# Half-width weight tiles in a Mamba-2 block's intra-chunk product, with later weight loads and a new engine order

## The chip, the cores and the metric

The kernel runs on the eight NeuronCores of one Trainium2 chip. Each core takes 2 of the 16 sequences and all weights; the cores exchange nothing. The metric is the device time in microseconds (us) of the slowest core.

## The reference

The input x is 16 sequences of 512 tokens with 256 features, float32. Two sublayers follow each other, each with a layer norm before and after it:

```
x = x + layernorm(attn(layernorm(x)))        # attn(u) = u + mamba2(u)
x = x + layernorm(ffn(layernorm(x)))

mamba2(u):
  z, xBC, dt = split(u @ in_proj_w.T)        # 512, 768 and 8 columns
  xBC = silu(conv of 4 taps along the tokens + bias)
  xs, B, C = split(xBC)                      # 8 heads of 64; state of 128
  dt  = softplus(dt + dt_bias);  dA = exp(-exp(A_log) * dt)
  S_t = dA_t * S_(t-1) + (dt_t * xs_t) B_t   # a recurrence over tokens
  y_t = S_t C_t + D * xs_t
  y   = rmsnorm(y * silu(z)) * norm_w
  return y @ out_proj_w.T

ffn(v): gelu(v @ ternary(W1).T + b1) @ ternary(W2).T + b2
  # ternary(W): each weight becomes -1, 0 or 1 times one scale per matrix
```

## The kernel before, in words

A core's two sequences are eight tiles of 128 tokens (t = 0 to 7), and the recurrence is computed in chunks of one tile. Within a chunk the output is a product of a masked and decayed 128 x 128 matrix R per head with the chunk's x ("intra"); what comes from earlier chunks goes through the state S ("inter", "state").

Every step of an engine is a small function (`conv_in`, `taps`, `softplus`, `decay`, `mix`, `intra`, ...), and one list, `ORDER`, of pairs of a name and an index, sets for all engines together in which order they run: `run` walks the list and calls the steps that belong to its engine. An engine runs its own steps strictly in this order and waits on semaphores inside each. A pair whose function does nothing for that index (as "inter", 0) costs nothing.

What the steps around the change do:

- Loads. SP issues x tiles 0 and 1, w_dt, w_x in two halves, w_z, x tiles 2 and 3, then w1, w_out and w2 (L495 to L505, through `load`, L490), and afterwards runs the "store" steps. One "x tile" here is 256 tokens. ACT issues four small loads.
- Start. DVE's "ln1" and "u" normalize x (L712, L719, L730), POOL's "ln1 pow" raises to the power -1/2 (L542), PE's "uT" transposes (L1230), ACT's "uT hi" copies the transposed tile as its high part (L1060), DVE's "uT lo" takes the rest (L736). ACT splits w_dt (L1032), w_x and w_z (L1041) and w_out (L1045) into high parts, POOL's "w lo" (L579) makes the low parts; products are done in parts to keep float32 precision. "mask" (L549 to L559) fills two constant rows on POOL. "a log" (L1050) is ACT's first exponential. "warm" on PE (L1465) are products of constants.
- Convolution. PE's "conv in" makes twelve channel groups (six for each sequence; L1267, L1285), ACT's "tap0" and "tap1" (L1071, L1081) and DVE's "taps" (L753) apply the four taps, POOL's "add tap1" (L599) adds one of them, ACT's "silu" (L1087) ends a group. `conv_ps` counts the groups that PE has finished. PE's "z" (L1302) and ACT's "z silu" make the gate.
- Softplus. PE's "dt in" (L1248) and "dt" (L1256, transposes of 16 rows) bring dt; DVE's "softplus" is a chain of 16 small steps on 128 x 64 values (L768 to L794), with ACT's "softplus exp" between.
- Decays. "step decay", PE's "sums" and "head sums", DVE's "split sums" and PE's "diff" (L1335) lead to ACT's "decay" (L1137), which writes R; DVE's "mix" (L877) multiplies R by the masked product of B and C; PE's "intra" (L1377) multiplies R with x into the bank pY, and DVE's "y" and "gate" (L886, L894) read it.
- FFN weights. ACT's "abs sum" (L1055) sums the magnitudes of w1 and of w2, PE's "abs sums" (L1341) adds them over the partitions, DVE's "w1" and "w2" (L837 to L845) make the ternary weights. POOL's "wout scale" (L587) multiplies w_out by norm_w.
- Tables. ACT has one table of functions loaded at a time. `use` (L1026) puts a table load into ACT's own list wherever a step needs another table than the step before it in `ORDER`: one for exp and ln, one for silu, one for gelu.
- FFN. "u2T", "up" (L1425), "gelu", "hidden hi/lo", "down" (L1454), with statistics and powers between.

Of the kernel before, what the change touches and what calls it, by code (L numbers as in the profile page):

```python
# [8 lines left out]
ALU = mybir.AluOpType  # L9
# [21 lines left out]
SP_STEPS = 16  # L31
# [6 lines left out]
    ("a log", 0), ("wdt hi", 0), ("uT hi", 0), ("tap1", 10), ("w hi", 0), ("uT hi", 1), ("tap1", 11),  # L38
    ("ln1 pow", 0), ("ln1 pow", 1), ("w hi", 1), ("w hi", 2), ("warm", 0), ("x state", 7), ("w lo", 0),
    ("scale state", 7), ("scale state", 0), ("scale state", 3), ("w lo", 1), ("tap0", 0), ("tap1", 0), ("tap0", 1),  # L40
# [78 lines left out]
def build(nc, x, w_dt, w_x, w_z, w_out, w1, w2, cols, rows, b2, out):  # L119
# [30 lines left out]
    with ExitStack() as ctx:  # L150
# [337 lines left out]
        def _(sy):  # L488
            def load(dst, src, done):
                sy.dma_start(dst, src).then_inc(done, 16)  # L490
# [3 lines left out]

            load_x(0)  # L495
            load_x(1)
            load(wdt_f[:], w_dt, w_ld["wdt"])
            load(wx_f[:, 0:3], w_x[:, 0:3], w_ld["wx0"])
            load(wx_f[:, 3:6], w_x[:, 3:6], w_ld["wx1"])
            load(wz_f[:], w_z, w_ld["wz"])  # L500
# [1013 lines left out]
```

## Time and profile before

| | us |
|---|---|
| median of three runs | 151.03 (150.67 to 152.75) |
| the profiled execution | 151.22 |
| its span, first to last instruction, slowest core | 149.4 |
| spans of the eight cores | 147.2 to 149.4 |

The profile shows one execution on its slowest core. PE is TensorE's products, PEld its weight loads (they overlap PE), DVE is VectorE, ACT ScalarE, POOL GpSimd, SP SyncE; SPq is the queue of SP's transfers. Times in the rows are from the start of the span. The ends of matmuls are modelled, so the start-to-start distance of products says more than their length.

| busy, share of the span | |
|---|---|
| PE | 129.1 us, 86% |
| PEld | 109.1 us, 73% |
| DVE | 117.4 us, 79% |
| ACT | 105.4 us, 71% |
| POOL | 99.8 us, 67% |

### The profile page before, as it was taken

Reading aid. Unit: us, or ns where it says so; the run is one execution under the profiler, and the core shown is the slowest. Engines: PE = TensorE matmul, PEld = TensorE weight load, DVE = VectorE, ACT = ScalarE, POOL = GpSimd, SP = SyncE. Lnnn points to the kernel's source line nnn. Section 1 sums busy time; section 2 is a strip of 40 time slices with the busy share of each in tenths; the row PEclk is TensorE's granted clock in tenths of the full one; section 3 lists DMA queues with packets and bytes.
Section 4 is the critical chain, followed back from the end, with each engine's and each line's share of the span. In section 5 each row is a group of like instructions: output and inputs, shape, how many; then the busy total and the mean of one; then the engine's idle time right before and its main releaser. Section 6 shows DMA issues by size and latency. Waiting matters only on the chain.

```text
span 149.4 us, 2739 instructions; the slowest of 8 cores (147.2 to 149.4 us)
## 1 busy us (share of the span) xinstructions
PE 129.1 (86%) x825; PEld 109.1 (73%) x825; DVE 117.4 (79%) x257; ACT 105.4 (71%) x200; POOL 99.8 (67%) x129
## 2 busy tenths in 40 slices
PE   0877999999775899999999999999999999699730
PEld 0646858676564678776897898798999999598720
DVE  0354598898987999999798999999978888455952
ACT  2115999999989689899975555873957965946600
POOL 8216995699069279799999999669655767626010
PEclk9999999999999699999999999999999999999998
DMA  2899930000000000000000000000000020200202
GB/s 54 193 275 328 323 156 22 0 2 0 2 2 0 0 0 4 0 0 0 4 0 0 2 7 0 0 0 0 4 0 0 0 75 2 70 0 7 70 0 70
DMA packets 3554, 6.25 MB, mean 42 GB/s; under 512 B 722, under 2 KB 2772, under 8 KB 3284
## 3 DMA queue, kind: packets, MB, share of 16 engines
q1 hardware_dynamic: 3248, 6.04, 12.7%
q8 instruction: 7, 0.11, 0.3%
q10 hardware_dynamic: 292, 0.04, 0.3%
q14 instruction: 7, 0.06, 0.1%
HBM read 5.03 MB, written 1.05 MB: 41 GB/s over the span
## 4 chain that ended last, share of the span: by engine, by line
PE 51%; ACT 16%; issue 12%; DMA 8%; POOL 4%; DVE 4%; SPq 1%; POOLq 1%; DVEq 0%; ACTq 0%
PE pY L1377 9%; DMA wz_f<-w_z 8%; PE pZ L1403 8%; PE pC L1425 6%; PE pT L1230 5%; PE pC L1454 4%; PE pE L1386 4%; PE pG L1366 4%; ACT L1026 3%; ACT xbc L1081 3%; PE pZ L1302 3%; PE pE L1335 3%; ACT acc L1071 3%; PE pC L1267 2%; ACT xbc L1087 2%
## 5 line engine op out<-in xcount | busy, mean ns | idle before, releaser
L1209 ACT ACTIVATE w_f<-pC,colp 128x256 f32<-128x256 f32 x32 | 13.2, 470 | 8.5 <-PE pC L1425 7.1
L753 DVE SCALAR_TENSOR_TENSOR acc<-pC,colp,acc 128x510 f32<-128x510 f32 (+2 forms) x24 | 16.5, 739 | 0.6 <-ACT acc L1071 0.4
L1425 PE MATMUL pC<-wz_hi,w_t 128*128 128x256 f32 x64 | 16.6, 296 | 0.1
L1377 PEld LDWEIGHTS pY<-xtok,R 128*128 128x128 f32 x128 | 15.2, 192 | 1.6 <-issue 1.2
L1425 PE MATMUL pC<-wz_lo,w_t 128*128 128x256 f32 x64 | 15.8, 282 | 0.0
L1377 PE MATMUL pY<-xtok,R 128*128 128x64 f32 x128 | 15.3, 272 | 0.0
L1026 ACT ACT_TABLE_LOAD x10 | 12.8, 1283 | 2.8 <-issue 2.6
L1454 PE MATMUL pC<-w_t,uTh 128*128 128x256 f32 x56 | 13.4, 280 | 0.0
L1454 PE MATMUL pC<-w_t,uTl 128*128 128x256 f32 x56 | 13.3, 278 | 0.0
L1137 ACT ACTIVATE R<-pE 128x512 f32<-128x512 f32 x16 | 9.6, 598 | 5.0 <-PE pE L1335 4.8
L1425 PEld LDWEIGHTS pC<-wz_hi,w_t 128*128 128x128 f32 x64 | 12.2, 190 | 1.2 <-issue 0.7
L599 POOL TENSOR_TENSOR acc<-acc,xbc 128x511 f32<-128x511 f32 x10 | 12.6, 1283 | 0.0
L1425 PEld LDWEIGHTS pC<-wz_lo,w_t 128*128 128x128 f32 x64 | 12.2, 191 | 0.2 <-issue 0.2
L542 POOL TENSOR_TENSOR rsf<-vef,mhalf 128x2 f32<-128x2 f32 x4 | 3.0, 750 | 13.4 <-DVE vef L719 13.4
L970 DVE TENSOR_TENSOR uTl<-w_f,uTh 128x512 fp32r<-128x512 f32 x10 | 8.3, 833 | 3.6 <-ACT uTh L1218 3.5
L658 POOL TENSOR_TENSOR wx_f<-wx_f 128x512 f32<-128x512 f32 x6 | 9.7, 1611 | 2.1 <-DVE wx_f L869 2.1
L877 DVE SCALAR_TENSOR_TENSOR R<-R,bg 128x1024 f32<-128x1024 f32 x8 | 10.0, 1248 | 1.0 <-ACT R L1137 0.8
L644 POOL TENSOR_TENSOR wx_f<-xtok,rowp 128x512 f32<-128x512 f32 x8 | 9.1, 1139 | 2.5 <-ACT xtok L1148 2.5
L1454 PEld LDWEIGHTS pC<-w_t,uTh 128*128 128x128 f32 x56 | 10.5, 188 | 0.2 <-POOL uTl L684 0.2
L1454 PEld LDWEIGHTS pC<-w_t,uTl 128*128 128x128 f32 x56 | 10.5, 188 | 0.1
L1267 PE MATMUL pC<-uTh,wx_hi 128*128 128x512 f32 (+1 forms) x28 | 10.4, 385 | 0.1
L684 POOL TENSOR_TENSOR uTl<-w_f,uTh 128x512 fp32r<-128x512 f32 x6 | 7.7, 1291 | 3.6 <-ACT uTh L1218 3.6
(196 smaller groups left out, 434.7 us busy)
## 6 DMA issues: line engine op xcount, KB each, us to landing
w_f<-w SPq DMA_DIRECT2D x2, 1024.0 KB, 15.8
X<-x SPq DMA_DIRECT2D x4, 256.0 KB, 10.2
out<-acc SPq DMA_DIRECT2D x8, 128.0 KB, 1.7
wx_f<-w_x SPq DMA_DIRECT2D x2, 384.0 KB, 9.9
wz_f<-w_z SPq DMA_DIRECT2D x1, 512.0 KB, 11.8
wout_f<-w_out SPq DMA_DIRECT2D x1, 512.0 KB, 15.4
b2f<-b ACTq DMA_DIRECT2D x2, 1.0 KB
colp<-cols ACTq DMA_DIRECT2D x1, 26.5 KB, 3.3
```

What stands on the lines that cost most here:

```text
L599: nc.gpsimd.tensor_tensor(acc[q % RING][:, 1:L], acc[q % RING][:, 1:L], xbc[q // CH][:, q % CH, 1:L], ALU.add).then_inc(tap1_added, 1)
L658: nc.gpsimd.tensor_tensor(xd[t % J][:], t1[:], xd[t % J][:], ALU.add).then_inc(yx_ready, 1)
L753: nc.vector.scalar_tensor_tensor(acc[q % RING][:, tap:L], conv_bank(q)[:, 0:L - tap], colp[:, w:w + 1], acc[q % RING][:, tap:L], ALU.mult, ...
L877: nc.vector.scalar_tensor_tensor(Rt, Rt, F32_MAX, bg[t % J][:, 1, :].unsqueeze(1).to_broadcast([P, NH, P]), ALU.min, ALU.mult).then_inc(mi ...
L1026: nc.scalar.preload_act_table_set(table)
L1137: nc.scalar.activation(R[:, t % TB, 4 * k:4 * k + 4, :], pE[:].rearrange("p (h t) -> p h t", h=4), ACT.Exp).then_inc(exp_half, 1)
L1209: nc.scalar.activation(hf[q % 2][:, c, :], pF[q % 2][:, c * HALF:(c + 1) * HALF], ACT.Gelu, bias=colp[:, m:m + 1]).then_inc(gelu_ready, 1)
L1267: nc.tensor.matmul(conv_bank(q)[:, half], wx_hi[:, m, c, :], part[:, c, cols], start=first, stop=False)
L1377: last = nc.tensor.matmul(pY[:, cols], R[:, t % TB, h, :], xtok[t % XTOKS][:, cols], start=True, stop=True)
L1403: last = nc.tensor.matmul(pP[:, j * DM:(j + 1) * DM], part[t % J][:, c, :], w[:, c, :], start=(c, k) == (0, 0), stop=(c, k) == (KI - 1, 2))
L1425: last = nc.tensor.matmul(pF[q % 2][:, c2 * HALF:(c2 + 1) * HALF], w1_t[:, c, m * P:(m + 1) * P], part[n % 2][:, c, :], start=(c, k) == (0 ...
L1454: last = nc.tensor.matmul(f_out(n, j), part[:, c, j * P:(j + 1) * P], w2_t[:, c, :], start=False, stop=(c, j) in last_of_bank and part is hl)
```

## The change

Five edits. First, "intra" loads R in two halves of 64 columns, each of which writes its own half of the partitions of pY: twice as many products, each with half the weights. Second, w_dt is loaded after w_z instead of ahead of w_x. Third, SP waits until four convolution groups are done (`conv_ps` is 4) before it issues w1, w_out and w2. Fourth, the softplus chain has 15 steps: its copy and its addition of the bias become one step, the wait for the warm products moves to the second step, and "softplus exp" waits for two steps instead of three. Fifth, `ORDER` is another list.

```
-SP_STEPS = 16
+SP_STEPS = 15
...
             load_x(1)
-            load(wdt_f[:], w_dt, w_ld["wdt"])
             load(wx_f[:, 0:3], w_x[:, 0:3], w_ld["wx0"])
             load(wx_f[:, 3:6], w_x[:, 3:6], w_ld["wx1"])
             load(wz_f[:], w_z, w_ld["wz"])
+            load(wdt_f[:], w_dt, w_ld["wdt"])
             load_x(2)
             load_x(3)
+            sy.wait_ge(conv_ps, 4)
             load(w1_f[:], w1, w_ld["w1"])
...
                 if n == 0:
                     dve.wait_ge(dt_ps, B)
+                    dve.wait_ge(w_ld["rows"], 16)
+                    op = nc.vector.tensor_tensor(rc, dt_ps_v[:, :, 0, :],
+                                                 rowp[:, DTB].unsqueeze(1).to_broadcast([P, T, NH]), ALU.add)
+                elif n == 1:
                     dve.wait_ge(warm_ps, WARMS)
-                    op = nc.vector.tensor_copy(rc, dt_ps_v[:, :, 0, :])
-                elif n == 1:
                     op = nc.vector.tensor_tensor(v, dt_ps_v[:, :, 1, :], rc, ALU.add)
                 elif n == 2:
-                    dve.wait_ge(w_ld["rows"], 16)
-                    op = nc.vector.tensor_tensor(v, v, rowp[:, DTB].unsqueeze(1).to_broadcast([P, T, NH]), ALU.add)
-                elif n == 3:
                     dve.wait_ge(sp_exp, 1)
...
                 for h in range(NH):
                     cols = slice(h * HD, (h + 1) * HD)
-                    last = nc.tensor.matmul(pY[:, cols], R[:, t % TB, h, :], xtok[t % XTOKS][:, cols],
-                                            start=True, stop=True)
+                    for half in (slice(0, P // 2), slice(P // 2, P)):
+                        last = nc.tensor.matmul(pY[half, cols], R[:, t % TB, h, half], xtok[t % XTOKS][:, cols],
+                                                start=True, stop=True)
```

The order of each engine's steps, where the prediction speaks of it (steps that do nothing for their index are left out):

```
ACT before: a log, wdt hi, uT hi 0, w hi 0, uT hi 1, w hi 1, w hi 2, tap0 0, tap1 0, tap0 1, tap1 1, tap0 2, tap1 2,
  tap1 3, z silu 0, uT hi 2, tap0 3, dt copy 0, abs sum 0, uT hi 3, wout hi, tap1 4, tap1 5, dt copy 1, z silu 1,
  tap0 4, tap0 5, softplus exp, z silu 2, silu 0, silu 1, silu 2, silu 3, z silu 3, tap1 6, silu 4, silu 5, tap1 7,
  z silu 4, tap0 6, log dt, tap0 7, x token 0, sum exps, x token 1, abs sum 1, diff lhs 0, tap1 8, decay 0, ...
ACT after: uT hi 0, a log, w hi 0, uT hi 1, w hi 1, wdt hi, w hi 2, tap0 0, tap1 0, tap0 1, tap0 2, tap1 1, tap1 2,
  z silu 0, uT hi 2, tap0 3, dt copy 0, tap1 3, z silu 1, uT hi 3, abs sum 0, tap0 4, silu 0, dt copy 1, tap1 4,
  tap1 5, tap0 5, softplus exp, z silu 2, wout hi, silu 1, silu 2, silu 3, z silu 3, tap1 6, tap0 6, tap0 7,
  z silu 4, log dt, tap1 7, sum exps, x token 0, silu 4, z silu 5, abs sum 1, diff lhs 0, silu 5, decay 0, ...
DVE before: ln1 0, u 0, ln1 1, uT lo 0, u 1, uT lo 1, ln1 2, ln1 3, u 2, taps 0, uT lo 2, u 3, b2, uT lo 3, taps 1,
  softplus 0 to 2, taps 2, softplus 3 to 15, step decay, dt floor, w1, taps 3, split sums 0, dt decay,
  split sums 1, w2, mix 0, new state 0, taps 4, inter decay 1, y 0, scale state 1, mix 1, ...
DVE after: ln1 0, u 0, ln1 1, uT lo 0, u 1, uT lo 1, ln1 2, ln1 3, u 2, u 3, b2, uT lo 2, taps 0, uT lo 3, taps 1,
  softplus 0, softplus 1, taps 2, softplus 2 to 14, dt floor, step decay, w1, taps 3, split sums 0, dt decay,
  split sums 1, w2, new state 0, mix 0, taps 4, scale state 1, y 0, inter decay 1, gate 0, mix 1, ...
POOL before: ln1 pow 0, ln1 pow 1, w lo 0, w lo 1, w lo 2, ln1 pow 2, wdt lo, mask, ln1 pow 3, wout scale, wout lo,
  add tap1 0 to 5, log dt rows, ...
POOL after: mask, ln1 pow 0, ln1 pow 1, w lo 0, w lo 1, w lo 2, ln1 pow 2, ln1 pow 3, wdt lo, add tap1 0, add tap1 1,
  wout scale, add tap1 2 to 5, wout lo, log dt rows, ...
PE before: warm 0 to 3, uT 0, warm 4 to 6, uT 1, conv 0 to 3, warm 7, z 0, uT 2, dt in 0, z 1, conv 4, uT 3, ...
  head sums 1, diff 0, abs sums 1, diff 1, B and G 0, diff 2, xT 2, conv 10, B and G 1, state 0, z 6, diff 3,
  inter 1, intra 0, diff 4, conv 11, ...
PE after: warm 0 to 4, uT 0, warm 5 to 7, uT 1, conv 0 to 3, z 0, uT 2, dt in 0, z 1, uT 3, dt 0, conv 4, ...
  head sums 1, diff 0, abs sums 1, z 6, xT 1, B and G 0, diff 1, B and G 1, state 0, xT 2, diff 2, inter 1, diff 3,
  intra 0, diff 4, conv 10, conv 11, ...
```

By these lists ACT's own order switches tables ten times before the change (the page counts ten loads) and twelve times after it.

## Rows read from the trace of the kernel before

**Rows 1.** The head of the page: span, and the slowest of the cores.
```profile
span 149.4 us, 2739 instructions; the slowest of 8 cores (147.2 to 149.4 us)
```

**Rows 2.** The chain that ended last, at the start (start, length, what).
```profile
3.26 11.79 DMA wz_f<-w_z
```

**Rows 3.** Stretches: length, busy us of each engine, PE clock, DMA, GB/s.
```profile
30.00:40.00 10.00, 8.91 (x36) 6.33 (x35) 9.26 (x28) 9.91 (x18) 7.49 (x7) 1.00 0.00 2
...
57.00:108.00 51.00, 50.62 (x354) 43.11 (x353) 48.35 (x92) 38.51 (x78) 44.23 (x47) 1.00 0.00 1
...
122.50:149.40 26.90, 18.06 (x143) 16.77 (x141) 15.31 (x42) 12.93 (x29) 9.64 (x15) 0.98 0.09 30
```

**Rows 4.** Timeline to 22 us (start, length, engine, what [idle before]).
```profile
6.72 0.71 POOL L542 TENSOR_TENSOR rs<-ve,mhalf 128x2 f32<-128x2 f32 x1 [2.58 <-DVE ve L719]
8.02 0.83 PE L1230 MATMUL pT<-ident,u 128*128 128x128 f32 x4
10.32 0.20 ACT L1032 CAST wdt<-wdt_f 128x16 fp32r<-128x16 f32 x1 [4.21 <-DMA wdt_f<-w_dt]
10.43 0.58 ACT L1060 CAST uTh<-pT 128x512 fp32r<-128x512 f32 x1
11.61 0.83 ACT L1041 CAST wx_hi<-wx_f 128x768 fp32r<-128x768 f32 x1 [0.60 <-DMA wx_f<-w_x]
15.07 1.05 ACT L1041 CAST wz_hi<-wz_f 128x1024 fp32r<-128x1024 f32 x1 [0.84 <-DMA wz_f<-w_z]
19.60 0.29 POOL L549 TENSOR_SCALAR_AFFINE_SELECT drhs<-drhs 128x128 fp32r<-128x128 f32 x1
21.03 0.94 POOL L559 CAST drhs<-drhs 128x896 fp32r<-128x896 f32 x1
```

**Rows 5.** Transfers (us to landing: x tile 0, w1), stretches' GB/s, timeline.
```profile
X<-x SPq DMA_DIRECT2D x1, 256.0 KB, 4.5
...
w_f<-w SPq DMA_DIRECT2D x1, 1024.0 KB, 15.0
...
3.00:10.00 7.00, 5.76 (x18) 4.19 (x18) 2.95 (x12) 1.13 (x2) 1.80 (x5) 1.00 0.84 223
10.00:18.00 8.00, 5.95 (x39) 5.19 (x39) 3.39 (x10) 5.77 (x10) 6.15 (x4) 1.00 1.03 326
...
5.88 0.74 SPq L490 DMA_DIRECT2D w_f<-w  x1
18.09 0.62 PE L1285 MATMUL pY<-uTh,wx_lo 128*128 128x512 f32 x2
23.86 1.92 ACT L1055 ACTIVATE R<-w_f 128x2048 f32<-128x2048 f32 x1
```

**Rows 6.** Timeline of DVE: a softplus step, the second ternary pass, the first mix.
```profile
30.37 0.23 DVE L773 TENSOR_TENSOR pE<-pE,rowp 128x64 f32<-128x64 f32 x1
51.17 2.35 DVE L845 SCALAR_TENSOR_TENSOR w_t<-w_f,thr,w_t 128x2048 fp32r<-128x2048 f32 x1
53.79 1.23 DVE L877 SCALAR_TENSOR_TENSOR R<-R,bg 128x1024 f32<-128x1024 f32 x1 [0.26 <-POOL bg L651]
```

**Rows 7.** Timeline of ACT: a table load and the activation after it.
```profile
51.74 1.28 ACT L1026 ACT_TABLE_LOAD   x1
53.03 0.60 ACT L1092 ACTIVATE sz<-pZ 128x512 f32<-128x512 f32 x1
```

**Rows 8.** The chain's first intra; its loads (busy, mean ns); loads in the timeline.
```profile
57.33 1.73 PE pY L1377 x16
...
L1377 PEld LDWEIGHTS pY<-xtok,R 128*128 128x128 f32 x128 | 15.2, 192 | 1.6 <-issue 1.2
...
29.24 0.32 PEld L1256 LDWEIGHTS pG<-ident,xtok 16*128 16x128 f32 x4 [0.41 <-ACT xtok L1103]
29.42 0.14 PEld L1256 LDWEIGHTS pG<-ident,xtok 16*128 16x128 f32 x1
29.59 0.30 PEld L1341 LDWEIGHTS pT<-absum,ones 128*128 128x128 f32 x2
```

More of the change, by code:

```diff
@@ L766, in softplus @@
                     dve.wait_ge(dt_ps, B)
+                    dve.wait_ge(w_ld["rows"], 16)
+                    op = nc.vector.tensor_tensor(rc, dt_ps_v[:, :, 0, :],
+                                                 rowp[:, DTB].unsqueeze(1).to_broadcast([P, T, NH]), ALU.add)
+                elif n == 1:
                     dve.wait_ge(warm_ps, WARMS)
-                    op = nc.vector.tensor_copy(rc, dt_ps_v[:, :, 0, :])
-                elif n == 1:
                     op = nc.vector.tensor_tensor(v, dt_ps_v[:, :, 1, :], rc, ALU.add)
                 elif n == 2:
-                    dve.wait_ge(w_ld["rows"], 16)
-                    op = nc.vector.tensor_tensor(v, v, rowp[:, DTB].unsqueeze(1).to_broadcast([P, T, NH]), ALU.add)
-                elif n == 3:
                     dve.wait_ge(sp_exp, 1)
                     op = nc.vector.tensor_scalar(d, e, 2.0, None, ALU.add)
+                elif n == 3:
+                    op = nc.vector.reciprocal(rc, d)
                 elif n == 4:
-                    op = nc.vector.reciprocal(rc, d)
+                    op = nc.vector.tensor_tensor(z, e, rc, ALU.mult)
                 elif n == 5:
-                    op = nc.vector.tensor_tensor(z, e, rc, ALU.mult)
+                    op = nc.vector.tensor_copy(zs, z)
                 elif n == 6:
-                    op = nc.vector.tensor_copy(zs, z)
+                    op = nc.vector.tensor_tensor(qq, z, zs, ALU.mult)
                 elif n == 7:
-                    op = nc.vector.tensor_tensor(qq, z, zs, ALU.mult)
-                elif n == 8:
                     op = nc.vector.tensor_scalar(p, qq, 1.0 / 11, None, ALU.mult)
-                elif n < 13:
-                    op = nc.vector.scalar_tensor_tensor(p, p, 1.0 / (27 - 2 * n), qq, ALU.add, ALU.mult)
+                elif n < 12:
+                    op = nc.vector.scalar_tensor_tensor(p, p, 1.0 / (25 - 2 * n), qq, ALU.add, ALU.mult)
+                elif n == 12:
+                    op = nc.vector.scalar_tensor_tensor(pp, p, 1.0, z, ALU.add, ALU.mult)
                 elif n == 13:
-                    op = nc.vector.scalar_tensor_tensor(pp, p, 1.0, z, ALU.add, ALU.mult)
-                elif n == 14:
                     op = nc.vector.tensor_scalar(ds, v, 0.0, None, ALU.max)
@@ L1095, in softplus_exp @@
                 use(EXP_LN)
-                act.wait_ge(sp_step, 3)
+                act.wait_ge(sp_step, 2)
                 nc.scalar.activation(sp[:, 1], sp[:, 0], ACT.Abs).then_inc(sp_abs, 1)
```

148 lines of the change are left out of this document (73 added, 75 removed), and 8 rows, old and new, of the table ORDER.

## Prediction

> **What bounds the kernel now.** I read the head of the page first, then the busy time by stretch, the chain that ended last, the timeline of each engine, and last the landing times of the transfers. The profiled execution took 151.22 us, 1.8 us around a span of 149.4 us, and the median of the runs is 151.03, so I sum against 151.2 and take 0.2 off at the end [rows 1]. Three stages show. Until about 16 us the kernel waits for inputs: the chain runs through the load of w_z, 11.79 us from issue to landing [rows 2]. From 20 to 45 us ACT and DVE are nearly full and PE is not; in the ten us from 30 they have 9.91 and 9.26, PE 8.91 [rows 3]. From 57 to 108 us PE is busy 50.62 of 51 us, but DVE is close behind with 48.35, and POOL has 44.23 [rows 3]. After 122.5 us nothing is full (PE 18.06 of 26.9 us): a chain of statistics, powers and the last FFN products runs in turn, and no edit shortens it [rows 3]. So PE time saved in the long stage is worth something only until DVE fills up.
>
> **w_dt later, and ACT's new start.** ACT first waited 4.21 us for w_dt, until 10.32, and only then copied the first transposes (10.43), which PE had finished at about 8.85 [rows 4]. With w_dt off its head, that copy starts near 9.0. The load of the exp table, which was ACT's first work, before any input, now stands behind it, since "a log" comes second: 9.0 + 0.58 + 1.28 [rows 7] and a short exponential make 11.1. Then w_x (0.83, not before it lands; ACT got it at 11.6), the second copy (0.58), w_x again (0.83), w_dt (0.20) and w_z (1.05) end near 14.9, against 16.1 before [rows 4]. This gives 1.2 us, if w_z is there by 13.8. POOL's mask, 2.4 us from 19.60 to 21.97, now comes before its first power; POOL had been idle 2.58 us just there, so it is hidden, with 0.2 us to spare [rows 4].
>
> **w1, w_out and w2 after the fourth group.** SP waits until conv_ps is 4. Behind that wait on SP stand the three loads and, long after, the stores. Before, w1 was issued at 5.88 us and landed 15.0 us later, at 20.9, while w_z landed at 15.05. By then the engines had moved 7 us x 223 GB/s + 5.05 us x 326 GB/s = 3.2 MB, and all transfers issued up to the last x come to 2.3 MB [rows 5]. So 0.9 MB or more of what moved was the three later loads, and without them w_z should land 2 to 3 us sooner, and x tiles 2 and 3, queued behind it, three or more. If the late loads had taken nothing from the others, the gain is zero, and w_z at 15.05 as before leaves 0.0 of the 1.2 us. I take 13: w_z is then no longer late. On the other side, w1 is read by ACT's "abs sum 0", at 23.86 before and near 24.4 in the new order [rows 5]. The fourth group ended at 18.7 and should now end near 17.5 [rows 5]; the first x tile needed 4.5 us for 256 KB, and 768 KB more at 326 GB/s (10 to 18 us) take 2.4, so w1 lands at about 24.4. That is just in time; the case where it is late is a rival below. w_out is scaled later as well, and w2 is wanted after 40 us.
>
> **Softplus and the way to the first mix.** One DVE step of 16 goes, an addition of 0.23 us, on a full DVE [rows 6]. ACT's work between w_z and the softplus exponent is the old list less the split of w_out (as long as that of w_z, 1.05) plus one silu (a 512-column pass, about 0.6): the 1.2 us become about 1.6. DVE's softplus continues after its third pair of taps, so some 1.3 of these reach it, 1.5 with the dropped step. From there DVE's list up to the first mix is the same but for one state copy moved ahead of it (a 512-column pass, about 0.6), against which stand two short waits on ACT and PE that the earlier inputs may save. I take the first mix at 52.3 instead of 53.79: 1.5 us, and as its bounds 0 and 3 [rows 6]. Two more table loads come with the new order, 12 for 10, since silus 4 and 5 now stand between two exponentials; 2 x 1.28 = 2.56 us of ACT [rows 7]. By my sum the second decay then ends near 50.4, hidden behind DVE's second ternary pass, which ended at 53.5 [rows 6]; without that cover they would cost up to 2.6. In this trace an activation starts 0.01 us after a load ends [rows 7]. The Trainium skill (ScalarE: Activation LUTs, What ACT_TABLE_LOAD costs) adds a drain of some 1380 ns to each switch; its estimate for two more would be 5.3 us and would leave the cover behind, and the trace does not agree with it, so I keep 2.56.
>
> **Half tiles.** "intra" loads R (128 columns) and streams 64 columns of x, 16 pairs in 1.73 us, 108 ns a pair [rows 8]. What sets that pace? The ones product of "abs sums" streams a single column, and its two loads, 0.30 us together at 0.19 each, start 0.11 us apart as well, so it is the weight load and not the stream [rows 8]. With R in halves there are 32 pairs, each loading 64 columns into one half of the array and writing other partitions. From the bounds: if a half load still takes 108 ns and the pairs go in line, 3.46 us, 1.73 more each; if halves load side by side at half the time, 16 x 54 = 0.86, so 0.87 less. The nearest row is the dt transposes, whose four loads start 61 ns apart, the closest pairs in the trace [rows 8]: in line 32 x 61 = 1.95 us, side by side 16 x 61 = 0.98. Loads already overlap what follows them here (each lasts 192 ns at a pace of 108 [rows 8]), and the halves share no output, so I take side by side, 0.75 us less for each of eight: 6.0 us of PE. They don't all count. Of the 51 us DVE keeps 48.35, so the stage can shrink by 2.65 before DVE is the bound; I take 2.5 [rows 3]. What is late next is DVE, at the mixes and the y sums.
>
> The Trainium skill speaks for and against this: TensorEngine Tiling (Key Properties) lets different tiles load and multiply in parallel, while TensorE: Matmul & The Clock Gate (Part 3, The mechanism) lets a weight load pass a running product only where the row group differs, and the halves share theirs; by that the gain would be none. Here loads of the same rows do overlap products. Of two column tiles no run yet tells.
>
> **Sum.** 1.5 + 2.5 = 4.0 us: 151.2 - 4.0 = 147.2, on the median's scale 147.0. Own range 145.0 (the DVE stage overlaps better, 3 us at the start) to 148.5 (0.5 and 2.0).
>
> **Rivals.**
> *No gain from halves.* 32 pairs of 54 ns in line are 1.73 us, as now. For it: loads in one queue. Against it: nothing in these rows. Then only the start is left: 149.5.
> *Halves cost, the other side.* The pairs go in line at 61 ns, and PE empties where the shape changes: around the 16-row transposes the next load starts 0.17 us after the last one instead of 0.06, so 0.11 per change, two for each token tile [rows 8]. 1.95 + 0.22 - 1.73 = 0.44 us, eight times 3.5, and PE is the bound: 151.0 - 1.5 + 3.5 = 153.0. It decides from about 60 ns a pair. With 108 ns kept it is 13.8 us and 163.3. For it: nothing closer than 61 ns is in the trace. The Trainium skill (TensorEngine Tiling, Key Properties) says that a changed tiling mode drains the engine.
> *w1 late.* If the three loads share the engines equally, all land near 17.5 + 3.7 + 2.6 MB / 326 GB/s = 29 us and ACT stands at abs sum 0 for up to 4.8 us in the stage where it is the bound. Half of that is 2.4: 149.4; all of it 151.8. For it: w_z, issued 2.6 us before w1, landed well after bytes of w1 had moved. Against it: w1 then took 5.9 us from w_z's landing to its own, so it was not last.
> *The order doesn't do what it says.* A static order with late work at its head stalls whole engines; the z product moved ahead of the first B and G fills PE's gaps, and a convolution group behind them comes later. I see no such stall, and it lies in the bounds above.
>
> **How the numbers follow.** Forecast 0.50 (147.0); halves without gain 0.20 (149.5); halves that cost 0.12 at 153.0 and 0.05 at 163; w1 late 0.13 (149.4 to 151.8). 2%, about what a measurement here tells from no change, is below 148.0 or above 154.1. Nearly nine tenths of the forecast lie below 148.0, with a little of the cases around 149.5: 0.47. Above 154.1 lie the 163 case and part of the 153 case: 0.11. The rest, 0.42, is the same. The range leaves out the 163 case, the upper part of 153 and one in ten at the low end: 144.8 to 153.0; 145.0 to 148.5 is the forecast's own.
>
> **What would show it.** Right: the first copy on ACT near 9 us, w_z landing by 13, the first mix near 52.3; 16 half pairs side by side with an intra near 1.0 us, PE under 47 busy in the same work of the long stage, with idle time that DVE ends. Wrong: intras of 1.7 us or more, "abs sum 0" waiting for the load of w1, ACT late at the first decay with DVE waiting for it, or a start that gains nothing since w_z lands at 15 still.

## The result, and the profile after

The changed kernel took 155.09 us (median of 4, 154.50 to 156.12) and the kernel before 150.94 beside it: 1.029 times as long, with a 95% interval of 1.024 to 1.034. It is slower by 4.2 us, and outside the predicted range. In some executions of several kernels here, the one before included, two or more cores show a granted clock of 0.81 over most of their span; they are left out below, and where only a part of the cores was free of it, the text says which.

The profiled execution took 155.58 us. The first view is the cores of the changed kernel: span and mean granted clock.

```profile
core 0: 150.6 us, clock 0.973
core 1: 148.2 us, clock 0.975
core 2: 147.1 us, clock 0.993
core 3: 152.9 us, clock 0.953
core 4: 147.9 us, clock 0.974
core 5: 153.8 us, clock 0.953
core 6: 146.8 us, clock 0.993
core 7: 149.6 us, clock 0.985
```

Before, all cores lay between 147.2 and 149.4 us [rows 1]. Now two are faster than any of these, and two take 152.9 and 153.8; the slowest sets the time. The cores with the longest spans have the lowest clocks. Next, the chain that ended last on core 5 (start, length, what).

```profile
18.51 7.87 DMA w_f<-w
26.40 0.83 ACT R L1055
...
35.71 2.00 PE pZ L1302 x6
...
73.86 1.08 PE pY L1378 x32
...
91.35 1.96 PE pY L1378 x32
93.31 2.33 PE pZ L1404 x12
```

The load of w_z, which stood in the chain before [rows 2], is gone from it. In its place stands the load of w1, 7.87 us from its issue at 18.51. The half tiles do what they should: 32 half pairs in 1.08 us (1.73 before [rows 8]). But one intra takes 1.96, and the z products at 35.71 and the projection at 93.31 are stretched in the same way. Stretches of two cores of the changed kernel, with the columns of [rows 3] (the granted clock is the third number from the end):

```profile
core 5 of [0, 1, 2, 3, 4, 5, 6, 7], span 153.8 us
...
18.00:22.00 4.00, 3.72 (x19) 2.78 (x18) 3.17 (x9) 3.97 (x6) 2.11 (x4) 1.00 0.26 82
36.00:46.00 10.00, 9.82 (x42) 7.83 (x40) 8.16 (x19) 8.81 (x15) 4.04 (x6) 0.83 0.01 2
46.00:56.00 10.00, 8.20 (x32) 6.03 (x33) 8.12 (x17) 8.70 (x16) 5.44 (x7) 0.83 0.00 0
86.00:96.00 10.00, 8.13 (x92) 6.96 (x92) 8.59 (x19) 4.59 (x10) 6.45 (x11) 0.83 0.01 2
...
core 4 of [0, 1, 2, 3, 4, 5, 6, 7], span 147.9 us
...
18.00:22.00 4.00, 4.00 (x21) 3.21 (x20) 3.67 (x10) 3.97 (x7) 1.07 (x3) 1.00 0.84 300
36.00:46.00 10.00, 8.34 (x44) 6.56 (x43) 8.98 (x16) 9.94 (x16) 6.17 (x10) 1.00 0.00 1
```

A mean of 0.83 over ten us is a third of them at 1.2 GHz instead of 2.4. Core 5 has three such stretches, core 4 only the last; before, core 5 had one, from 46 to 56. And in the four us behind SP's wait core 4 drew 300 GB/s, core 5 only 82. ACT's timeline on core 5 (start, length, what [idle before]):

```profile
2.70 1.28 ACT L1060 ACT_TABLE_LOAD   x1 [2.70 <-issue]
9.68 0.59 ACT L1060 CAST uTh<-pT 128x512 fp32r<-128x512 f32 x1 [5.70 <-PE pT L1230]
10.29 1.28 ACT L1026 ACT_TABLE_LOAD   x1
...
11.70 0.82 ACT L1041 CAST wx_hi<-wx_f 128x768 fp32r<-128x768 f32 x1
...
13.75 1.05 ACT L1041 CAST wz_hi<-wz_f 128x1024 fp32r<-128x1024 f32 x1
...
26.40 1.93 ACT L1055 ACTIVATE R<-w_f 128x2048 f32<-128x2048 f32 x1 [2.13 <-DMA w_f<-w]
```

The split of w_z ends at 14.8 (16.1 before [rows 4]) and waits for nothing; abs sum 0 waits 2.13 us for w1. The other edits show in two groups of the page (busy, mean ns):

```profile
L1026 ACT ACT_TABLE_LOAD x12 | 15.4, 1283 | 0.2
...
L1378 PEld LDWEIGHTS pY<-xtok,R 128*64 128x64 f32 x256 | 8.9, 148 | 3.9 <-issue 2.1
```

Marks from DVE's timeline tell where a core loses time. "Softplus" is the start of its last step, "mix 0" and "mix 7" those of the first and the eighth mix, "residual" that of the first row of L1001 (the expectations call it the last residual); "stage" is from mix 0 to there.

| core | softplus | mix 0 | mix 7 | residual | stage | span |
|---|---|---|---|---|---|---|
| before, 5 (slowest) | 36.80 | 53.79 | 102.98 | 118.21 | 64.4 | 149.4 |
| before, 3 | 34.40 | 51.42 | 100.35 | 115.58 | 64.2 | 147.3 |
| after, 5 (abs sum 0 waits 2.13) | 37.39 | 57.06 | 109.20 | 122.54 | 65.5 | 153.8 |
| after, 0 (waits 1.62) | 36.89 | 53.91 | 105.92 | 119.26 | 65.4 | 150.6 |
| after, 6 (no wait) | 34.89 | 51.63 | 102.22 | 115.56 | 63.9 | 146.8 |

From softplus to mix 0 cores 0 and 6 need 17.0 and 16.7 us, core 5 needs 19.7: that is the low clock of 36 to 56 us, some 2.7 us. In the stage, cores 5 and 0 (low clock near 86) need 1.5 us more than core 6.

### The profile page after: what moved, and what is told of

The parts are those of the page before. It is cut to its first block, busy times and chain, and to the rows that moved or that the text cites. A ratio compares the mean times of both kernels' runs of the same rounds, so it can differ in the third digit from the quotient of the medians.

```text
span 153.8 us, 2997 instructions; the slowest of 8 cores (146.8 to 153.8 us)
## 1 busy us (share of the span) xinstructions
PE 129.8 (84%) x953; PEld 106.8 (69%) x953; DVE 117.6 (77%) x256; ACT 109.3 (71%) x203; POOL 95.4 (62%) x129
## 3 DMA queue, kind: packets, MB, share of 16 engines
HBM read 5.03 MB, written 1.05 MB: 40 GB/s over the span
## 4 chain that ended last, share of the span: by engine, by line
PE 48%; ACT 18%; issue 14%; DVE 8%; DMA 5%; POOL 4%; POOLq 1%; DVEq 0%; ACTq 0%
PE pZ L1404 7%; PE pC L1426 7%; ACT L1026 5%; DMA w_f<-w 5%; PE pC L1455 5%; PE pT L1230 4%; PE pY L1378 4%; PE pZ L1302 4%; PE pE L1387 3%; PE pC L1267 3%; PE pE L1466 3%; ACT xbc L1087 2%; ACT R L1055 2%; DVE R L877 2%; PE pG L1366 2%
## 5 line engine op out<-in xcount | busy, mean ns | idle before, releaser
L1026 ACT ACT_TABLE_LOAD x12 | 15.4, 1283 | 0.2
L1455 PE MATMUL pC<-w_t,uTh 128*128 128x256 f32 x56 | 14.0, 287 | 0.0
L1455 PE MATMUL pC<-w_t,uTl 128*128 128x256 f32 x56 | 13.6, 279 | 0.0
L1426 PEld LDWEIGHTS pC<-wz_lo,w_t 128*128 128x128 f32 x64 | 12.2, 191 | 0.0
L1378 PEld LDWEIGHTS pY<-xtok,R 128*64 128x64 f32 x256 | 8.9, 148 | 3.9 <-issue 2.1
L877 DVE SCALAR_TENSOR_TENSOR R<-R,bg 128x1024 f32<-128x1024 f32 x8 | 11.0, 1380 | 0.0
L1378 PE MATMUL pY<-xtok,R 128*64 128x64 f32 x256 | 10.0, 236 | 1.1 <-DVE wz_f L894 1.1
L624 POOL TENSOR_TENSOR drhs<-c_rhs,colp 64x512 fp32r<-64x512 f32 x8 | 9.3, 1161 | 2.3 <-PE pE L1335 2.3
L1335 PE MATMUL pE<-drhs,dlhs 128*128 128x512 f32 x16 | 7.9, 494 | 2.7 <-ACT R L1137 1.2
L1267 PE MATMUL pC<-uTl,wx_hi 128*128 128x512 f32 (+1 forms) x28 | 9.7, 361 | 0.0
L1404 PE MATMUL pZ<-wout_hi,wx_hi 128*128 128x256 f32 x32 | 9.7, 303 | 0.0
```

The lines of the kernel that those rows point to most:

```text
L624: nc.gpsimd.tensor_tensor(drhs[0:HALF_ROWS, heads], c_rhs[:, g].bitcast(F32).unsqueeze(1).to_broadcast([HALF_ROWS, NH // 2, P]), hsel.unsq ...
L877: nc.vector.scalar_tensor_tensor(Rt, Rt, F32_MAX, bg[t % J][:, 1, :].unsqueeze(1).to_broadcast([P, NH, P]), ALU.min, ALU.mult).then_inc(mi ...
L1026: nc.scalar.preload_act_table_set(table)
L1267: nc.tensor.matmul(conv_bank(q)[:, half], wx_hi[:, m, c, :], part[:, c, cols], start=first, stop=False)
L1378: last = nc.tensor.matmul(pY[half, cols], R[:, t % TB, h, half], xtok[t % XTOKS][:, cols], start=True, stop=True)
L1404: last = nc.tensor.matmul(pP[:, j * DM:(j + 1) * DM], part[t % J][:, c, :], w[:, c, :], start=(c, k) == (0, 0), stop=(c, k) == (KI - 1, 2))
```

## The experiments

The lines are those of each kernel; a kernel with a line less or more shifts them by one or two. All times are beside the kernel before on the same chip.

**SP's wait taken out (e1).**

```diff
-            sy.wait_ge(conv_ps, 4)
             load(w1_f[:], w1, w_ld["w1"])
```

> The changed kernel without SP's wait for the fourth convolution group: w1, w_out and w2 are issued right behind the last x tile, all else as changed. Theory LOAD (w1 lands near 26 us on half of the cores, ACT stands at abs sum 0, PE idles and its granted clock falls from 2.4 to 1.2 GHz between 36 and 56 us on these cores): abs sum 0 no longer waits, no core shows a clock under 0.95 between 36 and 56 us, the spans of the cores lie within 3 us of each other, and the time is 148.5 to 150.5. Theory HALF (shorter intras leave PE idle in the long stage, the clock falls between 86 and 96 us and that makes the slow cores): the spread stays 5 us or more and the time is 153 to 155.

Measured: 150.99 us, 1.002 of the kernel before (0.998 to 1.006), spans 147.6 to 149.2. abs sum 0 starts between 23.3 and 24.2 without a wait. LOAD holds in the stall and the spread; the time is 0.5 us above its range, and one core (6) still falls between 46 and 56 us, as five did in the kernel before. So 4.1 us of the loss are the wait, and the other four edits come to nothing together. The 4.0 us of the forecast had counted the wait's own part in bringing w_z in sooner, but w_z lands at 11.1 to 11.9 us here, without the wait, and at 10.8 to 12.2 with it (10.9 to 15.05 before). Part of HALF is right as well: four of the cores fall near 86 us (core 5, stretches):

```profile
36.00:46.00 10.00, 8.82 (x44) 6.64 (x42) 9.03 (x19) 9.94 (x16) 6.00 (x10) 1.00 0.01 2
...
86.00:96.00 10.00, 9.18 (x102) 8.14 (x103) 8.27 (x18) 3.92 (x10) 5.65 (x10) 0.83 0.01 2
```

**Only w_out and w2 behind the wait (e2).**

```diff
-            sy.wait_ge(conv_ps, 4)
             load(w1_f[:], w1, w_ld["w1"])
+            sy.wait_ge(conv_ps, 4)
             load(wout_f[:], w_out, w_ld["wout"])
```

> The changed kernel with w1 issued before SP's wait, and only w_out and w2 behind it. LOAD, if it is w1's landing alone: as without the wait, 148.5 to 150.5, w1 landed by 23 us, spans within 3 us. LOAD, if it is a late transfer as such, of w_out or w2 too: 152 to 155. HALF: 153 to 155.

Measured: 150.76 us, 1.000 (0.997 to 1.003), spans 147.5 to 148.7. That is 0.3 us above LOAD's first range and far from its second: of the three loads it is w1's landing that costs. w_out and w2 may come as late as here, w1 may not.

**Full tiles in the changed kernel (e3).**

```diff
-                    for half in (slice(0, P // 2), slice(P // 2, P)):
-                        last = nc.tensor.matmul(pY[half, cols], R[:, t % TB, h, half], ...)
+                    last = nc.tensor.matmul(pY[:, cols], R[:, t % TB, h, :], ...)
```

> The changed kernel with the intra product in full tiles again (16 pairs of 128 columns). HALF: intra takes 1.7 us again, PE is full between 57 and 100 us, no core's clock falls between 86 and 96 us, and the time is no longer than with half tiles, 152 to 154 (what is left is the stall at abs sum 0). LOAD: the spread and the fall between 36 and 56 us stay, and some of 8 x 0.65 = 5 us of PE comes on top: 155.5 to 159.

Measured: 154.86 us, 1.025 (1.020 to 1.030): as long as with halves, and between the two ranges. No core falls near 86 us; core 5, after a wait of 1.57 us at abs sum 0, falls from 36 to 56 us as in the changed kernel:

```profile
36.00:46.00 10.00, 9.69 (x42) 7.79 (x41) 8.25 (x16) 8.80 (x15) 4.63 (x8) 0.83 0.01 2
...
86.00:96.00 10.00, 9.21 (x75) 8.60 (x72) 8.56 (x21) 5.83 (x14) 7.80 (x11) 1.00 0.01 3
```

Core 3 waited nearly as long at abs sum 0, 1.53 us, and kept its clock: its mix 0 is at 53.83, core 5's at 56.15, so the fall itself costs 2.3 us. PE's pauses ahead of it are the same on both (core 3, then core 5; the idle time stands in brackets):

```profile
29.55 0.42 PE L1256 MATMUL pG<-ident,xtok 16*128 16x16 f32 x4 [0.96 <-ACT xtok L1103]
35.12 0.47 PE L1302 MATMUL pZ<-wz_hi,uTh 128*128 128x512 f32 x1 [1.95 <-ACT sz L1092]
...
29.28 0.42 PE L1256 MATMUL pG<-ident,xtok 16*128 16x16 f32 x4 [0.95 <-ACT xtok L1103]
34.85 0.47 PE L1302 MATMUL pZ<-wz_hi,uTh 128*128 128x512 f32 x1 [1.95 <-ACT sz L1092]
```

The stage takes 65.8 us on all cores, against 63.9 with halves where the clock stays and 65.5 where it falls. So the halves save 1.9 us, of which the clock takes back 1.5; and the new order's stage, with the same full tiles, is some 1.4 us longer than the old one's (64.2 to 64.5).

**Half tiles alone (e4)**, in the kernel before.

```diff
-                    last = nc.tensor.matmul(pY[:, cols], R[:, t % TB, h, :], ...)
+                    for half in (slice(0, P // 2), slice(P // 2, P)):
+                        last = nc.tensor.matmul(pY[half, cols], R[:, t % TB, h, half], ...)
```

> The kernel before with half tiles alone (old order, old loads, 16 softplus steps). HALF: PE idles in the long stage, some cores show a clock of 0.85 or less in a ten-us stretch there, and the time is 151.5 to 154. LOAD: intra 1.1 instead of 1.73 us, some 2.5 us of it counts, and the time is 148 to 149.5 with spans within 3 us.

Measured: 150.61 us, 0.997 (0.994 to 1.001), spans 147.0 to 148.3. No core falls before 136 us but for the old place between 46 and 56: here HALF fails, and LOAD's size is too large. The stretch from mix 0 to mix 7 of core 6 (columns as above; PE's busy time first, DVE's third):

```profile
53.24:101.81 48.57, 44.93 (x435) 34.27 (x434) 47.38 (x86) 37.29 (x74) 43.73 (x45) 1.00 0.01 2
```

PE is now free for 3.6 us, and DVE is at 98%. From mix 0 to mix 7 the cores save 0.4 us (cores 0 and 2) to 1.4 (core 5, from 49.2 to 47.8), each against itself before; DVE then stands in the way. How much depends on POOL: on cores 0, 2 and 6 two of the mixes, beside a POOL product, take 2.06 and 1.73 us instead of 1.22, and DVE is busy for some 47.4 us; on cores 3 and 7, where no mix takes more than 1.45, it is busy for 46.3 of 47.7.

**w1 alone behind the wait (e5)**: w_out and w2 follow when it has landed.

```diff
             load(w1_f[:], w1, w_ld["w1"])
+            sy.wait_ge(w_ld["w1"], 16)
             load(wout_f[:], w_out, w_ld["wout"])
```

> The changed kernel with w1 still behind the fourth convolution group, but w_out and w2 issued only once w1 has landed, so that w1 has the core's queues to itself. Theory SHARE (w1 is late because w_out and w2 move beside it on the same core): w1 lands by 24 us on every core, abs sum 0 waits on none, no core's clock falls between 36 and 56 us, time 150 to 151.5. Theory CORES (eight cores draw their weights at the same moment, and some are served later): abs sum 0 still waits 1 us or more on two cores or more, and the time is 152.5 to 155.

Measured: 152.72 us, 1.014 (1.009 to 1.019): between the two. abs sum 0 waits at most 0.40 us, so SHARE is right in part: on the late cores w1 takes 5.8 to 6.1 us from issue to landing, with the other two loads beside it 6.8 to 7.9. Its first bytes still come late there, 1.5 to 2.2 us after the issue on cores 1, 5 and 7. And now w_out is late, on cores 1, 3, 5 and 7 above all. POOL on core 7:

```profile
30.48 1.84 POOL L589 TENSOR_SCALAR wout_f<-wout_f,colp 128x256 f32<-128x256 f32 x4 [3.32 <-DMA wout_f<-w_out]
```

Behind it on POOL stand the tap additions and the rows of log dt, and mix 0 moves from 51.7 on core 0 to 54.9 on core 7, with the clock at 1.00. With all three loads behind the wait, either w1 or w_out came late; w_out first was not run.

**abs sum 0 later (e6)**: six steps later on ACT, its product three steps later on PE, in `ORDER` alone.

```diff
-    ("abs sum", 0), ("tap0", 4), ("silu", 0), ("dt copy", 1), ("tap1", 4), ("tap1", 5), ("tap0", 5),
+    ("tap0", 4), ("silu", 0), ("dt copy", 1), ("tap1", 4), ("tap1", 5), ("tap0", 5), ("abs sum", 0),
...
-    ("abs sums", 0), ... ("conv in", 9), ("z", 2), ("z", 3),
+    ... ("conv in", 9), ("z", 2), ("z", 3), ("abs sums", 0),
```

> The changed kernel with its late loads, but abs sum 0 six steps later on ACT (behind tap0 5) and its product, abs sums 0, three steps later on PE (behind z 3). Theory STALL (the loss is ACT standing at abs sum 0, and the PE idleness and lower clock that follow from it): no wait over 0.3 us at abs sum 0, no core under a clock of 0.95 between 36 and 56 us, spans within 3 us of each other, time 150 to 151.5 as without SP's wait. If the late transfers cost time in another way (beside other traffic, or at w_out and w2): 152.5 to 155.

Measured: 155.00 us, 1.027 (1.016 to 1.038): STALL's numbers were missed, though abs sum 0 waits nowhere, and the time is in the other theory's range. ACT and PE on core 3:

```profile
25.98 0.78 ACT L1070 ACTIVATE acc<-pC,colp 128x512 f32<-128x512 f32 x1 [2.02 <-PE pC L1284]
...
35.35 0.47 PE L1301 MATMUL pZ<-wz_hi,uTh 128*128 128x512 f32 x1 [3.79 <-ACT sz L1091]
```

ACT is free for 2.02 us just where abs sum 0 stood: it had filled a gap, as long as itself, before the fourth tap of the next group. By this trace, moved into full work it cost its own 1.9 us, and PE then stood for 3.79 us, after which the clock fell on all eight cores (0.83 to 0.91 between 36 and 46). At the same place PE waited 0.26 us (core 5) in the kernel before, and waits 1.67 in the new order where w1 is in time. In the changed kernel the four late cores have 1.97 there, and 5.6 us ahead of it another wait, at dt 1, of 0.59 (core 7), 1.06 (0), 1.13 (3) and 1.57 (5): the two with the longest fall. That looks like a matter of how long PE stood, but e3 speaks against it: pauses of 0.96 and 1.95 us on core 3 left the clock as it was, 0.95 and 1.95 on core 5 did not. Each fall here came behind a pause of PE; which pauses bring it, these runs don't show. So e6 doesn't settle whether late transfers cost time without a stall; it only shows that this move isn't the way out.

**No wait and full tiles (e7)**: the edits of e1 and e3 together.

> The changed kernel without SP's wait and with full tiles in intra: what the halves are worth in the new order when w1 is in time. Theory BOUND (DVE, ACT and POOL set the pace of the long stage, and with halves PE idles so much that its clock falls near 86 us and takes the gain back): no core falls between 86 and 96 us, first mix to last residual is 65.8 us instead of 63.9 (65.5 with the fall), time 150.8 to 151.9. If the halves are worth the 2.5 us of the prediction: 153 to 154.

Measured: 151.50 us (one execution), spans 148.9 to 149.7, the stage 65.8 us and no fall on any core near 86. BOUND holds in its stage, its clock and its range. What the halves are worth is less sure: 0.5 us beside e1, which ran on another chip, and 0.1% when each is taken beside its own kernel before (1.003 and 1.002); one execution tells no more.

**The start as before (e8)**: e2 with a log first on ACT, mask behind wdt lo on POOL, four warm products ahead of the first transposes.

```diff
+    ("a log", 0),
     ("uT hi", 0), ("add tap1", 11), ("ln1", 0), ("warm", 0), ("tap1", 10),
-    ("mask", 0), ("u", 0), ("a log", 0),
+    ("u", 0),
...
-    ("warm", 4), ... ("uT", 0),
+    ... ("uT", 0), ("warm", 4),
...
     ("wdt lo", 0),
+    ("mask", 0),
```

> The changed kernel with w1 ahead of SP's wait, and the start's order as before: a log first on ACT, mask behind wdt lo on POOL, and only four warm products ahead of the first transposes. Theory START (the new order gives back at the start what the earlier inputs win: one table load of 1.28 us behind the first transposes, and 0.9 us of mask ahead of the first power): the first copy near 8.3 us, w_z split from about 12 us, the softplus chain and the first mix 1 to 1.5 us earlier than with w1 first alone, time 149.0 to 150.0. If w_z or another transfer is then late, or the gain is lost by the first mix: 150.3 to 151.2.

Measured: 154.24 us, 1.019 (1.008 to 1.029): a miss. The first copy came at 8.86 and the split of w_x at 9.34, and so POOL began w_x's low part earlier, beside DVE's "u" of the second tile. DVE and POOL on core 5:

```profile
10.09 2.22 DVE L730 TENSOR_SCALAR u<-X,mv,rs 128x256 f32<-128x256 f32 x2
...
10.25 1.90 POOL L579 TENSOR_TENSOR wx_lo<-wx_f,wx_hi 128x768 fp32r<-128x768 f32 x1 [0.84 <-ACT wx_hi L1040]
```

"u" took 2.22 us instead of 0.73, until POOL was done, and the second transposes, the split of w_z (13.7 to 14.9 over the cores, 12.7 to 13.8 in e2) and softplus (36.2 to 38.9, 34.7 to 35.8 in e2) came later. One pass of "u" is drawn out like this on all eight cores, in the kernel before on three (0, 4 and 6), in e2 and the changed kernel, where a table load stands ahead of the split of w_x, on none. A second loss came on top: on cores 1, 4, 5 and 6 the clock fell too (0.83 to 0.86 from 26 to 36 us), and mix 0 comes at 54.7 to 55.7 there, at 52.9 to 54.1 on the others.

**SP's wait alone (e9)**, in the kernel before.

```diff
             load_x(3)
+            sy.wait_ge(conv_ps, 4)
             load(w1_f[:], w1, w_ld["w1"])
```

> The kernel before with SP's wait for the fourth convolution group alone (old order, full tiles). Theory LOAD: w1 lands between 23 and 26.5 us as in the changed kernel, and the old order reads it earlier (abs sum 0 at 21.5 to 23.9 us), so abs sum 0 waits on every core, by 1 to 4 us; spans 149 to 154, time 152.5 to 156. If the wait is harmful only together with the new order: no more than 151.5.

Measured: 156.75 us, 1.037 (1.033 to 1.040), a little above LOAD's range. Seven cores wait for w1, not eight: three of them by 0.13, 0.15 and 0.71 us, four by 2.4 to 3.6, and these four have spans of 154.1 to 155.9. ACT on core 3, then a stretch of core 7:

```profile
26.93 1.91 ACT L1056 ACTIVATE R<-w_f 128x2048 f32<-128x2048 f32 x1 [3.56 <-DMA w_f<-w]
```

```profile
26.00:36.00 10.00, 7.33 (x32) 5.40 (x31) 5.04 (x12) 6.56 (x10) 4.79 (x6) 0.80 0.55 192
```

**The intra of t = 4 in full (e10, e13)**, with e2's loads; PE had idle time there.

```diff
-                    for half in (slice(0, P // 2), slice(P // 2, P)):
+                    for half in ((slice(0, P),) if t == 4 else (slice(0, P // 2), slice(P // 2, P))):
```

> The changed kernel with w1 ahead of SP's wait, and the intra of one tile (t = 4) in full again, 0.65 us more of PE just ahead of the stretch in which the clock fell. Theory GAP (the clock falls since PE stands idle for some 2 of the 4 us ahead of intra 5; PE has time there, DVE sets the pace): no core's clock falls between 86 and 96 us, spans 147 to 148.3, time 149.4 to 150.4, so a slower product makes the kernel no slower or faster. If the fall comes all the same, or the 0.65 us count: 150.6 to 151.6.

> The same kernel as in the run before the last but two (w1 ahead of SP's wait, intra of t = 4 in full), whose records there show a granted clock of 0.81 from 26 us to the end on every core and so tell nothing of it. Theory GAP, unchanged: no core's clock falls between 86 and 96 us, first mix to last residual 63.9 to 64.3 us on every core, time 149.4 to 150.4. If the fall comes all the same, or the 0.65 us count: 150.6 to 151.6.

Neither run has a time that counts: e10's clock was 0.81 on all cores, e13's on cores 4 to 7. Cores 0 to 3 of e13 can be read. None falls near 86 us, the stage takes 63.9 to 64.0 us, and their spans are 147.4 to 147.8; in e1 and e2 nine of sixteen cores fell there. Core 0:

```profile
86.00:96.00 10.00, 9.50 (x107) 7.48 (x108) 9.56 (x22) 5.60 (x14) 6.31 (x10) 1.00 0.01 2
```

PE's pause ahead of intra 5 is 0.59 us instead of 1.09. In all executions of e10 and e13 together 20 cores stood on dies with no core at 0.81; none of them has a mean clock under 0.980, against 32 of e2's 80 at 0.979 or less. So GAP is borne out in its clock, on four cores by their stretches and on the others as far as a mean tells; its time is open.

**POOL's skip 4 earlier (e14)**, with e2's loads; a change of `ORDER` alone. What it aims at, in e2's timelines on core 2 (DVE's mixes 4 and 5, POOL, PE's intra 5):

```profile
77.23 1.22 DVE L877 SCALAR_TENSOR_TENSOR R<-R,bg 128x1024 f32<-128x1024 f32 x1
...
80.34 2.41 DVE L877 SCALAR_TENSOR_TENSOR R<-R,bg 128x1024 f32<-128x1024 f32 x1
...
79.63 1.03 POOL L624 TENSOR_TENSOR drhs<-c_rhs,colp 64x512 fp32r<-64x512 f32 x1
80.63 1.04 POOL L645 TENSOR_TENSOR wx_f<-xtok,rowp 128x512 f32<-128x512 f32 x1
...
85.82 1.87 PE L1378 MATMUL pY<-xtok,R 128*64 128x64 f32 x32 [1.09 <-DVE wz_f L894]
```

Mix 5 ends 1.1 us after POOL's second product, and a mix alone takes 1.2: it stood behind both. Intra 5, which needs this mix and the gate after it, waits for DVE, and runs at the lower clock.

```diff
-    ("diff rhs", 6), ("mask G", 5), ("diff rhs", 7), ... ("skip", 4),
+    ("skip", 4), ("diff rhs", 6), ("mask G", 5), ("diff rhs", 7), ...
```

> The changed kernel with w1 ahead of SP's wait, and POOL's skip 4 two additions earlier (ahead of diff rhs 6), so that not two POOL products in a row stand beside DVE's mix 5. Theory COLLISION (mix 5 takes 2.41 us instead of 1.22 since it waits for POOL's two products, and that idle time of PE brings on the lower clock): mix 5 takes 1.2 to 1.8 us, the fall between 86 and 96 us goes on most cores, time 149.3 to 150.4. If the collision only moves to another pair: 150.5 to 151.3.

Measured: on the six cores with the clock granted no fall near 86 us, stage 63.8 to 63.9 and spans 147.3 to 148.2; one execution counts, 150.64 us. Mix 5 took 1.98 us (core 0), a little over what was expected:

```profile
81.28 1.98 DVE L876 SCALAR_TENSOR_TENSOR R<-R,bg 128x1024 f32<-128x1024 f32 x1 [0.27 <-POOL bg L651]
```

Intra 5 waited 0.80 us instead of 1.09. Over all its executions the fall became rarer but did not go: of 40 cores on dies with none at 0.81, 11 have a mean clock of 0.973 to 0.976, as low as that of cores which fell. So COLLISION is borne out in part, in the clock and in the length of mix 5; one execution tells no gain.

**All edits but the wait and the order (e11)**, and **w_dt later alone (e12)**.

e11 has the edits of the diff ahead of the prediction without its wait and its list; the edits of both to `ORDER`, and e12's to the loads:

```diff
-            load(wdt_f[:], w_dt, w_ld["wdt"])
...
             load(wz_f[:], w_z, w_ld["wz"])
+            load(wdt_f[:], w_dt, w_ld["wdt"])
...
-    ("wdt hi", 0), ... ("w hi", 1),
+    ... ("w hi", 1), ("wdt hi", 0),
...
-    ("softplus", 2), ("taps", 2), ("softplus", 3),
+    ("taps", 2), ("softplus", 2), ("softplus", 3),
```

The last two lines are e11's alone.

> All edits but SP's wait and the order: halves, 15 softplus steps, w_dt loaded behind w_z, in the old order (only w_dt's split moved behind that of w_x, and the third pair of taps ahead of softplus 2). If the edits gain without the new order (0.3 of the halves, 0.2 of softplus, 0.5 of w_dt on the slow cores): first mix on the latest core by 53.0, time 149.2 to 150.4. If the start is set by something else (w_z, or POOL beside DVE): 150.5 to 151.2.

> The kernel before with w_dt loaded behind w_z alone, and its split moved behind that of w_x on ACT. If w_dt held up the first copies on the slow cores: first copy by 9.2 us on all cores, spread of the first mix between the cores under 1.5 us instead of 2.4, time 149.9 to 150.6. If w_z lands late as before (15 us on the latest core): 150.7 to 151.3.

Measured: e11 150.46 us, 0.996 (0.994 to 0.998), spans 147.0 to 148.6; e12 151.02, 1.000 (0.998 to 1.002). e11 is faster than the kernel before it, by 0.4%: the only comparison here with an interval below 1; among as many as these, so small a gain may be chance. It lies just above its first range, and its latest mix 0 is at 53.49, not at 53.0. In e12 the first copies come by 8.9 us, as the first theory wanted, and w_z lands by 13.4, and still the time is that of the second; the spread of mix 0 shrank from 2.4 to 0.8 us (52.4 to 53.3), but the quick cores came down to the slow ones: the first mix lies at 53.2 on six of eight. The cause is e8's: "u" stands beside POOL's low part of w_x on seven of the eight, and the one without it, core 6, is the earliest, at 52.4.

## Why the prediction was wrong, point by point

- **w1 just in time: the step that failed.** The landing at 24.4 us was a release at 17.5 plus 6.9 us, against a need at 24.4, with no margin. On core 5 both terms were too small. The release was given the 1.2 us that the split of w_z should win. But the fourth group reads w_x, and the split of w_x began at 11.70, behind the added table load, no sooner than before (11.61). The group's last products end at 18.48 (18.71 before):

```profile
17.86 0.62 PE L1285 MATMUL pY<-uTh,wx_lo 128*128 128x512 f32 x2
```

Then w1 took 7.87 us instead of 6.9, and landed at 26.38. On cores 1, 2, 4 and 6, released at 17.46 to 17.96, it took 4.7 to 5.4 us and was in time. On cores 0, 3, 5 and 7, released at 18.09 to 18.54, it took 6.8 to 7.9, and abs sum 0 waited 1.1 to 2.1. Without the wait on SP the time is 150.99 (e1), and the wait alone makes the old kernel slower by 3.7% (e9).

- **The rival "w1 late".** It had the place right, at 0.13. Its landing at 29 us was 2.6 too late, so that its 2.4 us of stall is near the 2.1 measured is luck. It left out that PE then stands too, at dt 1 and at z 2, and that two cores lose 2.7 us more at the lower clock. And it added the stall to 147, while the others' gain was not there.
- **Who is late.** In 18 to 22 us core 4 got 300 GB/s and core 5 only 82, mostly because core 5's bytes began late. Here is core 4 from 20.0 to 20.5 us, then core 5 in the same half microsecond and the next (the last number is GB/s):

```profile
20.00:20.50 0.50, 0.50 (x4) 0.41 (x3) 0.47 (x2) 0.50 (x2) 0.00 (x0) 1.00 1.02 426
...
20.00:20.50 0.50, 0.50 (x5) 0.41 (x4) 0.43 (x3) 0.49 (x2) 0.11 (x2) 1.00 0.00 0
20.50:21.00 0.50, 0.50 (x6) 0.46 (x4) 0.50 (x3) 0.50 (x2) 0.00 (x0) 1.00 0.69 131
```

From 21.5 to 22 us they drew 385 and 344 at once. In each pair of neighbours (0 and 1, 2 and 3, 4 and 5, 6 and 7) the core that issued first had its first bytes 0.9 to 1.0 us after the issue, the other 1.5 to 2.6 us after (2.4 on core 5); e3 and e9 repeat this in every pair, e5 and e6 in some. What holds the second core back is open; no run had one core load alone. Loading at once doesn't explain it: before, all eight cores drew 316 to 334 GB/s each from 10 to 18 us, so the 326 of the forecast is not the rate of a lone core. The Trainium skill (HBM Reference, Specifications (TRN2)) has the two cores of a domain share its bandwidth, some 358 GB/s for each. The trace agrees as far as these means go, with 316 to 334 on each of the eight; it doesn't follow from them that a start is late.

- **Start, 1.5 us.** That the split of w_z ended at 14.8 on core 5, forecast 14.9, is in part luck: the first copy came at 9.68 instead of 9.0, and the steps behind it overlap a little. The latest mix 0 went from 53.79 to 52.55 where w1 is in time (e2; in e1 52.61, but 53.60 on core 6 with its fall from 46 to 56 us). So 1.2 of the 1.5 us are there. The quick cores had less to gain: core 3 had ended the split at 13.6 before, and the first power moved from 5.67 there to 6.59 on all cores, behind the mask. e8 shows that more isn't had by undoing the new start.
- **Half tiles, 2.5 us.** Their pace was right: side by side, 1.08 us (forecast 0.98, 0.65 saved on each). DVE is the bound after that, as said, but earlier: 0.4 to 1.4 us count in the old order (e4), 1.9 in the new one, where 1.5 go to the clock on nine of sixteen cores. Why so few: DVE and POOL hold each other up, by e4's mixes, so the 2.65 us that DVE seemed to leave free were not all free. The rival "no gain from halves" named another cause; that its 149.5 is nearer is luck.
- **The order's own cost, put at nothing.** No stall was seen in the list, and the bounds held none. With full tiles its stage is 1.4 us longer than the old one (e3, e7); which step of it costs that, no run shows.
- **The sum where w1 is in time.** e2 measures the other terms together. The latest mix 0 comes 1.2 us sooner, and the stage on cores whose clock falls takes 65.4 to 65.5 us instead of core 5's 64.4: 1.4 for the order, less 1.9 for the halves, and 1.5 for the clock. What follows takes some 31.2 us in both. That leaves 0.2 us of the 4.0 forecast, and 150.76 was measured.
- **Softplus and tables.** The step less is there, and two more table loads are (the 12 of 1283 ns and the one at the start). No run took them singly; e11, which has the shorter softplus and the old tables, ends at 150.46.

The Trainium skill (TensorEngine Tiling, Key Properties) has different tiles load and multiply in parallel, and the Trainium skill (TensorE: Matmul & The Clock Gate, Part 3, The mechanism), with its rule by row group, would have left no gain. The trace agrees with the former: 32 pairs in 1.08 us, 34 ns a pair, though the halves share their rows.

The Trainium skill (SBUF — State Buffer, Who interferes with whom) has a DVE instruction with two inputs in that memory, or a copy or scalar operation in its fast mode, shut out a GpSimd instruction that reads there, and the other way round, whoever starts first. The trace agrees at the mix (2.41 instead of 1.22 us) and at "u" (2.22 instead of 0.73).

## What to carry to other kernels

Where a wait sends a load off later, size its landing from the core that is released last and served last, not from one core's rate, leave a margin, and ask what stands behind its reader. Where the time is that of the slowest of eight cores, a gain on the core of the profile counts only until the next one; read the same marks on all of them, before as well. PE time saved where PE is not the bound becomes idle time, and here a stretch at half the clock followed it on nine of sixteen cores; with a slower product in that gap none of four profiled cores fell (e13), and with a POOL step moved out of its way fewer did (e14).

## What the runs showed of the hardware

- The granted clock fell from 2.4 to 1.2 GHz for some us after PE had stood for 1.13 or 1.57 and then for 1.97 us (cores 3 and 5 of the changed kernel), and after 3.79 us in one on all eight cores (e6). After 1.06 and 1.97 us it stayed (core 0). But in e3 it stayed after 0.96 and 1.95 (core 3) and fell after 0.95 and 1.95 (core 5). In the long stage all sixteen cores of e1 and e2 have pauses of about 0.34, 0.45 and 1.09 us ahead of intra 5, and nine of them fell. What decides between two cores with the same pauses isn't shown.
- With the loads of all eight cores released within 1.1 us, the first bytes came 0.9 to 1.0 us after the issue on the first core of each pair and 1.5 to 2.6 us on the second; from 18 to 22 us core 4 got 300 GB/s and core 5, issued 1.05 us later, 82.
- A DVE operation beside a POOL product took two to three times its length: 2.41 us instead of 1.22 at the mix (e2), 2.22 instead of 0.73 at "u" (e8). Whether two meet can hang on less than 0.2 us: before, a pass of "u" took 1.89 us on core 0, where POOL began 0.15 us ahead of it, and 0.41 on core 1, where POOL began 0.14 behind.
